# Four turned strips of row maxima: four column strips of TensorE and four copies, or one strip and one copy

## The diff under test

The four turning matmuls of a half write to one strip of 32 partitions (96 to 127) of `front_bank`, side by side in its columns, where each had its own strip of 32 partitions and the same 128 columns. Their tile position on the array is that strip for all four, where it was one of four. The order of the loops over groups and query tiles is exchanged. ScalarE copies 32x512 once, where it copied 32x128 four times.

```diff
-                        for i in range(QT):
-                            for g in range(2):
-
-                                at = SLOT * (QT * g + i)
-                                mm = nc.tensor.matmul(front_bank[at:at + SLOT, 0:P], mt[:, 2 * half + g, i, :].bitcast(F32), ident[:],
-                                                      start=True, stop=True, tile_position=(0, at))
+                        for g in range(2):
+                            for i in range(QT):
+
+                                at = P * (QT * g + i)
+                                mm = nc.tensor.matmul(front_bank[BIAS_ROW:P, at:at + P], mt[:, 2 * half + g, i, :].bitcast(F32), ident[:],
+                                                      start=True, stop=True, tile_position=(0, BIAS_ROW))
                         mm.then_inc(mrow_ready, 1)
...
-                        for g in range(2):
-                            for i in range(QT):
-                                at = SLOT * (QT * g + i)
-                                last = nc.scalar.activation(qstack[t % 3][BIAS_ROW:P, 2 * half + g, i * P:i * P + P],
-                                                            front_bank[at:at + SLOT, 0:P], ACT.Copy)
+                        last = nc.scalar.activation(qstack[t % 3][BIAS_ROW:P, 2 * half:2 * half + 2, :].rearrange("p g t -> p (g t)"),
+                                                    front_bank[BIAS_ROW:P, :], ACT.Copy)
                         last.then_inc(mrow_taken, 1)
```

## The program it belongs to

```python
q = (x @ Wq).reshape(n, s, H, DH)
k = (x @ Wk).reshape(n, s, H, DH)
attn = jnp.einsum('nqhd,nkhd->nqkh', q, k) * scale
attn = jax.nn.softmax(attn, axis=-2)       # over the keys
z = jnp.einsum('nqkh,nkhd->nqhd', attn, v).reshape(n, s, d)
```

## Where the time went without the edit

| | before |
|---|---|
| median of 3 runs | 496.43 us (496.39 to 497.02) |
| profiled execution: time, span | 497.94 us, 495.8 us |
| TensorE (PE) busy | 463.5 us (93%) |
| ScalarE (ACT) busy | 393.1 us (79%) |
| VectorE (DVE) busy | 369.2 us (74%) |
| PE's share of the chain that ended last | 82% |
| turning matmuls, L453: records, median of one, first and last start | 256, 297 ns, 32.2 and 287.6 us |
| copies of the turned rows, L627: count, median of one, first and last start | 128, 267 ns, 32.7 and 289.0 us |

### One profiled run, no edit

The page is one execution under the profiler, slowest core; times in us unless marked ns, Lnnn a source line. Parts: engine busy times, 40 slices in busy tenths (PEclk is TensorE's granted clock), DMA queues, the critical chain, the costliest instruction groups (busy, mean ns, idle before and its releaser), DMA issues.

```text
span 495.8 us, 10264 instructions
## 1 busy us (share of the span) xinstructions
PE 463.5 (93%) x3473; PEld 357.2 (72%) x3473; DVE 369.2 (74%) x701; ACT 393.1 (79%) x763; POOL 244.9 (49%) x369
## 2 busy tenths in 40 slices
PE   2589999999999999999999989998999999999993
PEld 1377777777777777777777766876788888888882
DVE  2586777777777778778777884769869868976886
ACT  4637887787878887878777889897989998998991
POOL 7645524554676867797663130535234423342323
PEclk9998999999999999999999999999999999999998
DMA  3454354433224333432432007311100720072010
GB/s 111 129 146 129 82 146 113 114 82 107 70 66 129 111 83 65 119 80 61 128 109 65 1 1 116 81 44 42 42 2 1 142 50 2 25 131 38 0 44 21
DMA packets 33803, 37.53 MB, mean 76 GB/s; under 512 B 4108, under 2 KB 26552, under 8 KB 33752
## 3 DMA queue, kind: packets, MB, share of 16 engines
q1 hardware_dynamic: 33720, 36.88, 29.5%
q0 software_dynamic: 32, 0.00, 0.0%
HBM read 27.36 MB, written 9.50 MB: 74 GB/s over the span
## 4 chain that ended last, share of the span: by engine, by line
PE 82%; DVE 5%; ACT 4%; issue 2%; DMA 2%; POOL 2%; SPq 1%; POOLq 0%; DVEq 0%; ACTq 0%
PE bank L342 16%; PE bank L354 15%; PE bank L471 14%; PE bank L493 12%; PE bank L434 11%; PE bank L413 3%; PE bank L453 2%; DVE negmax L899 2%; PE bank L522 1%; PE bank L509 1%; PE bank L420 1%; DMA x<-L_attn_x 1%; ACT probs L642 1%; PE bank L539 1%; ACT kstack L604 1%
## 5 line engine op out<-in xcount | busy, mean ns | idle before, releaser
L899 DVE TENSOR_REDUCE negmax<-bank 128x2 f32<-128x512 f32 x256 | 169.7, 685 | 64.9 <-PE bank L434 64.2
L642 ACT ACTIVATE probs<-bank 128x512 f32<-128x512 f32 x256 | 144.6, 597 | 28.5 <-PE bank L471 27.1
L471 PE MATMUL bank<-qstack,kstack 128*128 128x256 f32 x512 | 121.6, 321 | 1.2 <-DVE negmax L899 0.8
L434 PE MATMUL bank<-kstack,qstack 96*128 96x256 f32 x512 | 106.5, 293 | 3.6 <-DVE negmax L899 1.7
L471 PEld LDWEIGHTS bank<-qstack,kstack 128*128 128x128 f32 x512 | 78.4, 190 | 35.2 <-ACT probs L642 20.1
L354 PE MATMUL bank<-kstack,w2h 128*128 128x512 f32 x256 | 100.7, 396 | 2.3 <-DVE probs L810 2.3
L604 ACT ACTIVATE kstack<-bank,vecs 128x512 fp32r<-128x512 f32 x128 | 87.9, 687 | 0.0
L434 PEld LDWEIGHTS bank<-kstack,qstack 96*128 96x128 f32 x512 | 81.2, 196 | 7.5 <-issue 3.8
L999 POOL TENSOR_TENSOR probs<-probs 128x512 f32<-128x512 f32 x27 | 42.7, 1582 | 86.6 <-DVE probs L810 86.6
L798 DVE TENSOR_TENSOR kstack<-probs,kstack 128x512 fp32r<-128x512 f32 x64 | 59.8, 947 | 16.0 <-ACT kstack L604 15.3
L493 PE MATMUL bank<-probs,vones 128*18 128x256 f32 x1024 | 67.8, 382 | 1.0 <-ACT probs L642 1.0
(11 more groups left out here) (128 smaller groups left out, 691.0 us busy)
## 6 DMA issues: line engine op xcount, KB each, us to landing
qk_parts<-parts SPq DMA_DIRECT2D x16, 512.0 KB, 2.9
kstack<-gate_weights SPq DMA_DIRECT2D x32, 256.0 KB, 5.4
qstack<-qk_parts SPq DMA_DIRECT2D x48, 128.0 KB
kstack<-qk_parts SPq DMA_DIRECT2D x192, 32.0 KB
w_raw<-L_ffn_W SPq DMA_DIRECT2D x16, 256.0 KB, 3.5
out<-probs SPq DMA_DIRECT2D x8, 128.0 KB, 1.8
x<-L_attn_x SPq DMA_DIRECT2D x1, 896.0 KB, 5.4
x<-L_attn_x SPq DMA_DIRECT2D x1, 128.0 KB, 2.3
```

The source lines that it names most:

```text
L434: mm = nc.tensor.matmul(row_bank(mid, h)[:, i * SEQ:i * SEQ + SEQ], q[0:BIAS_ROW, h // GH, i * P:i * P + P], k[0:BIAS_ROW, h, :], start=Tr ...
L471: mm = nc.tensor.matmul(st_bank[n % 3][:, i * SEQ:i * SEQ + SEQ], kstack[main % 3][:, head, i * P:i * P + P], qstack[main % 3][:, head // ...
L642: nc.scalar.activation(probs[:, n % NP].rearrange("p i t -> p (i t)"), st_bank[n % 3][:], ACT.Exp, scale=SCALE).then_inc(exp_done, 1)
L899: nc.vector.tensor_reduce(negmax[mid % 2][:, h, :], row_bank(mid, h)[:].rearrange("p (i t) -> p i t", i=QT), AX.X, ALU.max, negate=True).t ...
```

## Measured

The edit cost 3.6% of the run time.

The changed kernel takes 516.01 us (514.88 to 516.65, 6 runs) against 496.62 us (496.14 to 500.23, 6 runs), 19.4 us more between the medians. The ratio is 1.036 (95% interval 1.0334 to 1.0387): it is slower. The profiled execution took 516.11 us, its span is 513.9 us.

A forecast was written before the change was run, and what follows sets the result against it. TensorE was taken to bound the kernel: 496.4 us before, plus 17.3 us for 32 serial turning groups, less about 1 us at the start (16.3 us net), gives about 513 us, between 508 and 521; slower 0.93.

The forecast's parts named there:

- TensorE sets the pace and ScalarE does not: From 100 to 200 us: TensorE busy 49.3 and 49.5 of every 50 us; ScalarE's 16 us saving counts next to nothing.
- four matmuls in one strip run one after the other: Turning matmuls of each half: side by side in four strips before, they must follow each other in one; 0.54 us more.
- the serial group: Turning group of each half: eight records take 0.90 us instead of 0.36 us, 17.3 us in all over 32 halves.
- the 1 us taken off for the start: First halves, where TensorE is not yet full: about 1 us of the added time would not reach the end.
- weight loads might stop hiding in a single strip: Turning group: loads of one strip no longer hide behind other strips; allowed for by the range's upper end, 521 us.
- The other side: Turning matmuls overlap in one strip and the shorter copy clears 0.19 us some 44 times: near 488 us; faster 0.04.

## Looking back

### Why the prediction was right, and what it sized wrongly

The main cause of the 19.4 us is that four matmuls which ran side by side in four 32-column strips of TensorE must follow each other in one strip. On the chain that ended last their group takes 0.99 us instead of 0.36 us, there are 32 such groups, and TensorE had no gap to hide it in (busy 49.3 and 49.5 of 50 us in the two stretches from 100 to 200 us). With the four strips put back and only the single copy kept, the kernel took 497.2 us beside 498.2 us of the kernel before, a ratio of 0.999 (0.9964 to 1.0016); with the single strip and four copies it took 516.6 us.

- That TensorE sets the pace and ScalarE does not: right. ScalarE's busy time fell by 13 us, and it turned into waiting: 22.2 us of idle time ahead of the 32 copies, until the matmuls are done, where there were 2.1 us. The single copy alone changed a stretch of 28 groups from 232.61 to 232.59 us.
- That four matmuls in one strip run one after the other: right. In one strip, two strips and four strips the same eight records took 0.99, 0.57 and 0.36 us. It is the longest queue in one strip that counts: 8, 4 and 2 records. In every run a strip of the array goes with its own 32 partitions of PSUM, so the runs don't tell which of the two makes the matmuls queue.
- That the serial group takes 0.90 us: 0.09 us too small, and that is the step that was mis-sized. It came from a group of the whole array, four records in 0.45 us, and left out what a group in narrow strips costs once, 0.15 us by the line through the three sizes; each further record costs 0.105 us. That fixed part sat in the 0.36 us all along: 0.36 = 0.15 + 2 x 0.105. With 0.99 us the sum is 20.2 us instead of 17.3, and less the 1 us taken off for the start it gives 496.6 + 19.2 = 515.8 us, where 516.0 was measured and 513 forecast.
- The Trainium skill, page TensorEngine Tiling (Array Packing), section Key Properties, says that changing the tiling mode drains TensorE. The fixed 0.15 us fits that, and so does the score matmul behind each narrow group, 0.43 us instead of 0.24 us; no run here takes the change of mode away alone.
- That weight loads might stop hiding in a single strip, for which the upper end of the range was left: they added nothing to the matmuls. The loads do queue as well (busy 0.79 us for a group in one strip, 0.16 us in four). But a further record costs the same from two strips to one as from four to two, 0.105 us, about half of what its load (0.110 us) and its matmul (0.112 us on the whole array) would take one after the other. As 0.105 us is also close to a load alone, the runs don't tell which of the two queues sets the pace.
- That about 1 us is lost at the start, because TensorE is not yet full there: not shown. So it is in part luck that the sum with 0.99 us comes within 0.2 us of the measured time. A stretch of 28 groups, from the third to the 31st, got 17.58 us longer, 0.63 us for each. That leaves 1.8 of the 19.4 us for the other four groups, whose sum is 2.5 us. The traced pair can't place the rest: after the change the stretch starts 1.4 us earlier (46.84 us, before 48.25), as the trace of before had TensorE at a granted clock of 0.57 from 38 to 42 us, mostly the lower of its two levels, and the one after at 1.00; from 32 to 38 us the engine was busy 4.4 and 4.7 us. Two traces at 1.00 there, one strip and two strips, start the stretch 0.56 us apart where two groups at 0.42 us would make 0.84 us. So a third of the first two groups' cost is hidden, by estimate 0.4 us of their 2 x 0.63 us, less than the 1 us taken off.
- The other side, that matmuls in one strip overlap and that a shorter copy shortens the slow score matmul behind each group of value matmuls (488 us): neither half of it showed up. In one strip the group took 0.99 us, and the first score matmul behind a value group still takes 0.43 to 0.44 us.

### What to carry to other kernels

Where TensorE is full, look at what narrow matmuls share. Four of them in four column strips took 0.36 us here, where two matmuls of the same 128 columns to the whole array took 0.45 us; collecting their results in one strip, so that another engine can fetch them in one instruction, gave that back and made them 0.99 us. First see on the chain which engine has time to spare: here ScalarE had 10 us in every 50, and the 0.5 us saved on the copies of each half came out as waiting. Price a group in narrow strips by its longest queue in one strip plus a fixed part, taken from such a group in the trace, not from a group of the whole array.

### What the runs showed of the hardware that was not expected

A group of matmuls in 32-column strips took 0.15 us plus 0.105 us for every f32 record of 128 columns in its fullest strip, on three points (0.36, 0.57 and 0.99 us). The value matmuls fit it, 0.99 us for 4 records of 256 columns in each of four strips, if a record of twice the columns takes twice as long.

In these runs ScalarE's copies overlap when they read the same 32 partitions of PSUM, and not when each reads another 32. Four copies of 32x128 out of one strip, 258 ns each (1032 ns), took 0.76 us together, 91 ns less at each of the three joints. Four of 267 ns out of four strips took 1.10 us, and two of 377 ns out of two strips 0.77 us: no overlap in either. Two 128x512 activations in a row, which both read all 128 partitions, took 1.09 us at 597 ns each, so they overlap too. The Trainium skill, page ScalarE: Activation LUTs, section What ACT_TABLE_LOAD costs, gives about 93 ns of overlap for back-to-back activations; the trace agrees for one strip (91 ns), and for copies that change the strip the measurement decides. That the strip is the reason is argued from these cases; no run varied it alone.
